# Graph attention in a GNN and feed-forward kernel: rows of four edge slots per node, the left side added by the gathering DMA, partial rows merged at the end

### What is the reference?

```python
def _L1_gnn_ref(x, edge_index, rms_w, W_down, Wl, Wr, att, W_up):
    N = 2500
    E = 40000
    IN = 1024
    HID = 256
    H = 4
    D = HID // H
    OUT = 1024
    EPS = 1e-06
    NEG_SLOPE = 0.2
    n = x.shape[0]
    ms = jnp.mean(jnp.square(x), axis=-1, keepdims=True)
    x = x * jax.lax.rsqrt(ms + EPS) * rms_w
    x = x @ W_down
    loop = jnp.arange(n, dtype=edge_index.dtype)
    src = jnp.concatenate([edge_index[0], loop])
    dst = jnp.concatenate([edge_index[1], loop])
    xl = (x @ Wl).reshape(n, H, D)
    xr = (x @ Wr).reshape(n, H, D)
    msg = xl[src] + xr[dst]
    act = jnp.where(msg > 0, msg, NEG_SLOPE * msg)
    e = jnp.einsum('ehd,hd->eh', act, att)
    m = jax.ops.segment_max(e, dst, num_segments=n)
    p = jnp.exp(e - m[dst])
    denom = jax.ops.segment_sum(p, dst, num_segments=n)
    alpha = p / (denom[dst] + 1e-16)
    out = jax.ops.segment_sum(alpha[..., None] * xl[src], dst, num_segments=n)
    out = out.reshape(n, HID)
    return out @ W_up
...
    x = x + _L0_gnn_ref(_layernorm(x, axis=-1), edge_weight, L0_gnn_bias, edge_index)
    x = x + _L0_ffn_ref(_layernorm(x, axis=-1)[None], ...)[0]
    x = x + _L1_gnn_ref(_layernorm(x, axis=-1), edge_index, ...)
    x = x + _L1_ffn_ref(_layernorm(x, axis=-1)[None], ...)[0]
```

### What was edited?

A row is now one lane of a group and holds four edge slots that all belong to one node; each node has as many rows as its edges and self loop need, rounded up, in 49 groups of 128 rows. The place of every edge is counted: a new stage `rank_edges` between routing and the experts counts edges per node and looks up each edge's base place, `run_experts` compares edges with their neighbours for the rank inside a block, and GpSimd scatters 160 columns of edges and 10 of self loops into the table. `attention_inputs` finds the node of each row, makes one-hot matrices for all groups, and adds four columns with the linear part of the scores to the left and right rows. In `attend` TensorE makes the right side once per row, ScalarE copies it to the four slots, and the indirect DMAs gather the left rows and add them to what the slots hold. The score, the best of four and the exponentials are then elementwise along the lane; TensorE sums four slots through the identity, and the sum and best of each row are kept. A new stage `merge_rows` finds the best score of each node by scans over the rows, fades the rows' sums and adds them into the nodes with one-hot matrices. The output stage subtracts the right side from the mean.

```diff
-NS = NG * SLOTS
+NG = 49
...
+HE = HD + NH
...
                     if n > 0:
                         sp.wait_ge(quantiser.done, unit_number["thin", n - 1] + 1)
                     sp.dma_start(raw_thin[:], q_down[n * P:(n + 1) * P, :]).then_inc(thin_here, 16)
+            sp.wait_ge(halves_stored, 32)
...
-            edge_link(nc.vector.memset(e.all_one[:], 1.0))
-            edge_link(nc.vector.tensor_scalar(bucket_i, raw.dst[:], 7, None, ALU.arith_shift_right))
...
-                                           ALU.mult, ALU.add).then_inc(edges_counted, 1)
-            dve.wait_ge(edges_counted, 1)
...
+            def take_edges():
+
+                dve.wait_ge(nodes_turned, 1)
+                turned_edges = small_ps[0:RP, 128:128 + 2 * RK].rearrange("p (n k) -> p n k", n=2)
+                nc.vector.tensor_copy(raw.node[:], turned_edges[:, 0, :])
+                edge_link(nc.vector.tensor_copy(turned_i[:], turned_edges))
+                edge_link(nc.vector.tensor_copy(raw.entry[:].rearrange("p k v -> p v k")[:, ::-1, :], turned_i))
+                edge_link(nc.vector.tensor_scalar(turned_i[:, 1, :], turned_i[:, 0, :], 7, None, ALU.arith_shift_right))
...
+def rank_edges(nc, c, raw, lo_rows, sent):
+
...
+        @block.vector
+        def _(dve):
+            link = Link(dve, step)
+            nc.vector.tensor_tensor(hi_hot[:], spread(raw.hi[:], 2, HIS), spread(c.iota[0:RP, 0:HIS], 1, RK),
+                                    ALU.is_equal).then_inc(hi_hots, 1)
...
+            for b in range(RBLOCKS):
+                after(dve, counted, b - 1)
+                nc.vector.tensor_tensor(lo_hot[:, b % 2, :, :], spread(raw.lo[:, b * RB:(b + 1) * RB], 2, P),
+                                        spread(c.iota[0:RP, 0:P], 1, RB), ALU.is_equal).then_inc(lo_hots, 1)
+
...
+            link(nc.vector.tensor_tensor_scan(flat(so_far[:]), c.ones[:, 0:1].broadcast_to([P, CELLS]), flat(counts[:]),
+                                              0.0, ALU.mult, ALU.add))
...
+            dve.wait_ge(rows_summed, 1)
...
+            link(nc.vector.tensor_tensor(so_far[:], so_far[:], spread(offset[:], 2, RK), ALU.add))
+            link(nc.vector.tensor_copy(place_i[:, 0, :], flat(so_far[:])))
+            link(nc.vector.tensor_scalar(place_i[:, 1, :], place_i[:, 0, :], 8, None, ALU.arith_shift_right))
+            link(nc.vector.tensor_copy(place[:, :, 0, :].rearrange("p k h -> p h k"), place_i[:, 1, :].rearrange("p (h k) -> p h k", h=HIS)))
+            link(nc.vector.tensor_scalar(place_i[:, 0, :], place_i[:, 0, :], 255, None, ALU.bitwise_and))
+            nc.vector.tensor_copy(place[:, :, 1, :].rearrange("p k h -> p h k"), place_i[:, 0, :].rearrange("p (h k) -> p h k", h=HIS)
+                                  ).then_inc(places_ready, 1)
+
+            def turn(b):
+                dve.wait_ge(row_here[b % 2], 16 * (b // 2 + 1))
+                after(dve, found_ready, b - 1)
+                nc.vector.tensor_scalar(lo_turned[:, b % 2, :], lo_row[:, b % 2, :], c.part[:, 0:1], None, ALU.is_equal
+                                        ).then_inc(lo_turns, 1)
+
+            def pick(b):
+                mine = slice(b * RB, (b + 1) * RB)
+                dve.wait_ge(found_ready, b + 1)
+                after(dve, picks, 2 * (b - 1))
+                nc.vector.tensor_tensor(picked[:, b % 2, :, :, :],
+                                        found_ps[0:RP, b % 2, 0:RB * 2 * HIS].rearrange("p (k v h) -> p k v h", k=RB, v=2),
+                                        spread(hi_hot[:, mine, :], 2, 2), ALU.mult).then_inc(picks, 1)
+                dve.wait_ge(picks, 2 * b + 1)
+                nc.vector.tensor_reduce(found[:, b % 2, :, :], picked[:, b % 2, :, :, :], AX.X, ALU.add).then_inc(picks, 1)
+                dve.wait_ge(picks, 2 * b + 2)
+                nc.vector.scalar_tensor_tensor(raw.base[:, mine], found[:, b % 2, :, 0], 256.0, found[:, b % 2, :, 1], ALU.mult, ALU.add)
+
+            turn(0)
+            for b in range(RBLOCKS):
+                if b + 1 < RBLOCKS:
+                    turn(b + 1)
+                pick(b)
+
...
+                               ).then_inc(node_row_here[b % 2], 16)
+            pool.wait_ge(addressed, 1)
+            for k in range(RK):
+                pool.indirect_dma_start(out=table, out_offset=bass.IndirectOffsetOnAxis(ap=address[0:RP, k:k + 1], axis=0),
+                                        in_=raw.entry[:, k, :], in_offset=None).then_inc(table_filled, 16)
+            for h in range(HIS):
...
+            def compare_block(b):
+
+                rank = Link(dve, rank_step)
+                rank.count = 2 * b + 2
+                mine = slice(b * RB, (b + 1) * RB)
+                dve.wait_ge(node_row_here[b % 2], 16 * (b // 2 + 1))
+                after(dve, compared, b)
+                rank(nc.vector.tensor_tensor(same[:], node_row[:, b % 2, :].rearrange("p (k e) -> p k e", k=RB),
+                                             spread(raw.node[:, mine], 2, RP), ALU.is_equal))
+                rank(nc.vector.tensor_tensor(same[:], same[:], spread(earlier[:], 1, RB), ALU.mult))
+                nc.vector.tensor_reduce(position[0:RP, mine], same[:], AX.X, ALU.add).then_inc(compared, 1)
+
...
+            def take(t, j):
                 dve.wait_ge(sided, t + 1)
-                nc.vector.tensor_scalar(both[:, bass.ds(t, 1), :], sides_ps[:, j:j + 1, :], 1.0, None, ALU.mult).then_inc(sides_taken, 1)
-
+                sides_now = sides_ps[:, j, :].rearrange("p (s f) -> p s f", s=2)
+                nc.vector.tensor_copy(both[:, t, :, 0:HD], sides_now).then_inc(sides_taken, 1)
                 dve.wait_ge(sides_taken, t + 1)
+                nc.vector.tensor_tensor(linear[:, j, :, :], both[:, t, :, 0:HD], spread(low_att[:], 1, 2), ALU.mult).then_inc(linears, 1)
+                dve.wait_ge(linears, 2 * t + 1)
+                nc.vector.tensor_reduce(both[:, t, :, HD:HE], linear[:, j, :, :].rearrange("p s (h d) -> p s h d", h=NH), AX.X, ALU.add
+                                        ).then_inc(linears, 1)
...
+            def match_rows():
+
+                dve.wait_ge(broadcast, 16)
+                for side in range(2):
+                    nc.vector.tensor_scalar(row.hot[:, side, :], row_lanes, float(side * P), c.part[:, 0:1], ALU.subtract, ALU.is_equal)
+
+            find_rows()
...
-def attend(nc, c, left_rows, both, right_parts, best, total):
-
-
-
-
-
...
-                rest = score_rest[:, j, :]
-                step(nc.gpsimd.tensor_tensor(score_parts[:, j, 0, :], score[:, j, :], c.ones[:, 0:GH], ALU.mult))
-                step(nc.gpsimd.tensor_tensor(rest, score[:, j, :], score_parts[:, j, 0, :], ALU.subtract))
...
+                    pool.indirect_dma_start(out=z[:, g % ZB, k, :], out_offset=None, in_=left_rows,
+                                            in_offset=bass.IndirectOffsetOnAxis(ap=c.table[:, g, k, 0:1], axis=0),
+                                            compute_op=ALU.add).then_inc(here[g % ZB], 16)
+
+        @block.scalar
+        def _(act):
+            def begin(g):
+                act.wait_ge(rights, g + 1)
+
+                after(act, values, g - ZB + 1)
+                nc.scalar.copy(z[:, g % ZB, :, :], spread(right_ps[:, g % 2, 0:HE], 1, SLOTS)).then_inc(begun, 1)
+
+            def exponentials(g):
+                act.wait_ge(scored, g + 1)
+
+                after(act, sums, g - VB + 1)
+                nc.scalar.activation(value[:, g % VB, :, :, HW], score[:, g % VB, :, :], ACT.Exp).then_inc(exps, 1)
+
+            def take_sums(g):
+                act.wait_ge(sums, g + 1)
+                nc.scalar.copy(row.sums[:, g, :], sum_ps[:, g % 2, 0:NH * HW1]).then_inc(taken, 1)
+
+            for g in range(3):
+                begin(g)
...
+            STEPS = 4
+
+            def score_edges(g):
+                link = Link(dve, step)
+                link.count = g * STEPS
+                mine = z[:, g % ZB, :, :]
+                dve.wait_ge(here[g % ZB], (g // ZB + 1) * SLOTS * 16)
+                link(nc.vector.scalar_tensor_tensor(weighted[:], mine[:, :, 0:HD], 0.0, spread(c.high_att[:], 1, SLOTS), ALU.max, ALU.mult))
+
+                after(dve, exps, g - VB + 1)
+                now = score[:, g % VB, :, :]
+                link(nc.vector.tensor_reduce(now, weighted[:].rearrange("p k (h d) -> p k h d", h=NH), AX.X, ALU.add))
+                link(nc.vector.tensor_tensor(now, now, mine[:, :, HD:HE], ALU.add))
+                link(nc.vector.tensor_reduce(row.best[:, g, :], now.rearrange("p k h -> p h k"), AX.X, ALU.max))
+                nc.vector.tensor_tensor(now, now, spread(row.best[:, g, :], 1, SLOTS), ALU.subtract).then_inc(scored, 1)
+
+            def make_values(g):
+                dve.wait_ge(exps, g + 1)
+                after(dve, sums, g - VB + 1)
+                mine = z[:, g % ZB, :, 0:HD].rearrange("p k (h d) -> p k h d", h=NH)
```

(228 more changed lines are left out.)

645 lines of the change are left out of this document (338 added, 307 removed).

### What does the profiler show before the change?

How to read it: one execution, slowest core, us unless ns; L and a number is a source line. 1 busy time by engine, 2 the same in 40 slices (tenths; PEclk the granted TensorE clock), 3 DMA queues, 4 the chain that set the end, 5 groups by cost and what they waited for, 6 DMA issues and landing times. The chain is left out here.

```text
span 1822.9 us, 25309 instructions
## 1 busy us (share of the span) xinstructions
PE 1493.4 (82%) x6811; PEld 918.9 (50%) x6861; DVE 1129.6 (62%) x2293; ACT 613.1 (34%) x1855; POOL 839.7 (46%) x1041
## 2 busy tenths in 40 slices
PE   2577766699992999999994757998999999679998
PEld 1566644344462444444443644666666666345554
DVE  8896334389961111112114857899888989379895
ACT  1367665301110000000001214666666667311110
POOL 2267667621103777672002337777777776000000
PEclk9888888899995999999997988999999999689999
DMA  8000000132215866666203212212222133200001
GB/s 322 1 1 1 1 1 1 40 116 58 67 28 184 297 220 222 213 209 218 102 23 118 72 45 61 58 58 57 54 57 58 58 53 40 110 9 12 35 23 44
DMA packets 61126, 152.41 MB, mean 84 GB/s; under 512 B 15737, under 2 KB 26992, under 8 KB 60918
## 3 DMA queue, kind: packets, MB, share of 16 engines
q1 hardware_dynamic: 28950, 91.81, 14.0%
q0 software_dynamic: 17664, 37.51, 8.9%
q10 hardware_dynamic: 14432, 22.16, 3.7%
HBM read 116.83 MB, written 34.43 MB: 83 GB/s over the span
## 5 line engine op out<-in xcount | busy, mean ns | idle before, releaser
L1124 PE MATMUL hidden_ps<-ixing_and_expert_weights,token_turned 128*128 x544 | 238.4, 596 | 0.4 <-issue 0.3
L1453 POOL DMA_INDIRECT left_of_edge<-left_rows,gather_index x200 | 192.3, 962 | 86.6 <-issue 47.2
L1082 POOL DMA_INDIRECT edge_rows<-edge_row,address x160 | 188.5, 1178 | 80.7 <-issue 67.9
L431 POOL TENSOR_TENSOR mix<-mix,ixing_and_expert_weights 128x256 f32 x224 | 162.4, 725 | 78.3 <-POOL mix L431 50.9
L692 PE MATMUL slot_product<-ixing_and_expert_weights 128*128 128x256 f32 x448 | 137.7, 455 | 73.6 <-ACT ixing_and_expert_weights L619 70.7
L1556 ACT ACTIVATE edge_value<-left_of_edge,edge_value 128x64 f32<-128x64 f32 x800 | 195.8, 336 | 0.1
L1198 DVE TENSOR_TENSOR expert_hidden<-hidden_ps,expert_bias 128x512 f32<-128x512 f32 x17 | 11.8, 691 | 260.1 <-PE hidden_ps L1124 260.1
L1124 PEld LDWEIGHTS hidden_ps<-ixing_and_expert_weights,token_turned 128*128 128x128 f32 x544 | 102.8, 192 | 124.2 <-issue 124.2
L692 PEld LDWEIGHTS slot_product<-ixing_and_expert_weights 128*128 128x128 f32 x448 | 95.2, 225 | 110.5 <-ACT ixing_and_expert_weights L611 57.8
L879 PE MATMUL node_product<-mix,ixing_and_expert_weights 128*128 128x512 f32 x320 | 143.8, 605 | 6.0 <-PEq L99 6.0
L1488 DVE TENSOR_REDUCE slot_best<-score_spread_ps 128x4 f32<-128x512 f32 x200 | 136.6, 684 | 4.7 <-PE score_spread_ps L1613 4.6
(11 more groups left out here) (320 smaller groups left out, 2701.8 us busy)
## 6 DMA issues: line engine op xcount, KB each, us to landing
ixing_and_expert_weights<-in_L_ffn_w SPq DMA_DIRECT2D x8, 4096.0 KB, 16.8
expert_weight<-in_L_ffn_w SPq DMA_DIRECT2D x8, 2048.0 KB, 9.9
token_rows<-mix SPq DMA_DIRECT2D x17, 512.0 KB, 14.0
slot_token<-token_rows ACTq DMA_DIRECT2D x17, 512.0 KB, 3.7
expert_rows<-expert_result ACTq DMA_DIRECT2D x17, 512.0 KB, 6.1
expert_bias<-in_L_ffn_b SPq DMA_DIRECT2D x16, 512.0 KB, 16.3
x_nodes<-in_x SPq DMA_DIRECT2D x9, 512.0 KB
out<-x_nodes SPq DMA_DIRECT2D x9, 512.0 KB
```

What stands on the lines that cost most here:

```text
L431: nc.gpsimd.tensor_tensor(mine, mine, sums[:, g // 2 % 2, g % 2:g % 2 + 1, :], ALU.add).then_inc(added, 1)
L1082: pool.indirect_dma_start(out=edge_rows, out_offset=bass.IndirectOffsetOnAxis(ap=raw.address[:, j:j + 1], axis=0), in_=raw.row[:, j, :], i ...
L1124: ins = pe.matmul(hidden_ps[:, j, cols], token_turned[:, j, k, :], weight1[:, buffer, k, cols], start=(k == 0), stop=(k == KT - 1))
L1453: pool.indirect_dma_start(out=left[:, j, k, :], out_offset=None, in_=left_rows, in_offset=bass.IndirectOffsetOnAxis(ap=index[:, j, k:k + 1 ...
```

### How long did it take before?

| | us |
|---|---|
| median of 3 runs | 1823.4 (1822.96 to 1824.21) |
| profiled execution, its own time | 1824.89 |
| its span in the profile | 1822.9 |
| busy in it: TensorE | 1493.4 |
| VectorE | 1129.6 |
| GpSimd | 839.7 |
| ScalarE | 613.1 |

### What did the forecast say?

GpSimd's gathers were to bound attention (-240 us); with ranking +65, merging +92, inputs +10, mixing -5, and output, experts' comparisons and barriers +12, the sum was -66: 1757 us, range 1695 to 1860.

### Did it help?

Run time went up by 3.6%.

| | us |
|---|---|
| before, median of 4 runs | 1823.81 (1822.96 to 1825.16) |
| after, median of 4 runs | 1887.54 (1883.53 to 1895.09) |
| ratio, after to before | 1.0359, 95% interval 1.0331 to 1.0388 |
| span of the profiled execution after | 1881.8 |

A forecast was written before the change was run, and what follows sets the result against it.

The forecast's parts named there:

- that step: In attention, four gathers per group at 0.96 us plus 0.31 us issue, 5.1 us; about 265 us with filling, so -240.
- GpSimd sets the pace there: In attention, GpSimd's 5.1 us per group exceeds VectorE's about 4.4 us and TensorE's about 3 us.
- three passes: In attention, VectorE's passes over 1024 elements per group, about 1.21 us each, like the score sum.
- The serial bookkeeping: Outside attention's main work, all new bookkeeping is serial: ranking +65, merging +92, attention inputs +10 us.
- Ranking: Between token sends and experts: one-hot blocks 23, passes 22, turning and picking 35 us, some 15 hidden; +65.
- the mixing ahead of it: Before ranking, the edge count leaves the mixing, giving -5 us.
- turning and picking: In ranking, ten blocks of it take 35 us.
- the overlap with the token sends: At ranking's start, some 15 us of the ranking hide under the token sends.
- Merging: After attention: scans and transposes 25, first fade 5, 49 additions with their one-hots about 62 us; +92.
- The inputs: Attention inputs gain row finding and matching on a VectorE busy for 82 of 116 us: +10 us.
- The scatter of the edges into their table: During the experts, 170 x 1.48 us after the addresses; should just end under the experts.
- The strongest way to slower: In attention, accumulating gathers read their target; at 1.75 rather than 1.27 us each, +94 us, 1851 us; slower overall 0.27.

### Why was the prediction wrong?

The kernel was forecast 66 us faster and came out 64 us slower, 1887.5 against 1823.8 us.

**The main cause is the price of the accumulating gather.** The prediction took a gather of the new attention stage at the price of the plain ones of the kernel before, 0.96 us and 0.31 us of issue, so 5.1 us per group and 265 us for the stage. An indirect DMA that adds to its target kept GpSimd 1.55 us (median), not 0.95, with rows of 1040 and of 1024 B alike. GpSimd issues 196 of them back to back, it is the engine that sets the pace, and so every tenth of a microsecond counts 196 times: 0.60 x 196 = 118 us. With plain copies in place of the additions, and nothing else changed (the messages then lack their right side), the kernel took 1790.0 us, 0.980 of before, instead of 1887.5 us; with rows cut to 1024 B but still added it stayed at 1889.4 us. The copies gave back 98 us and not 118, because with them VectorE held gathers up for 46 us in all, where it was 29 us with the additions.

**The second part is VectorE holding gathers up, which the sum left out.** A gather that starts while VectorE multiplies messages and weights, both in SBUF, ends 1.42 us after that instruction does, whenever in it the gather started. This happens to nearly one gather per group, 43 of them, and (1.694 - 1.548) x 196 = 29 us went there; with the weights read from PSUM instead, the mean gather fell to 1.55 us and the kernel to 1861.2 us. The Trainium skill, page "SBUF — State Buffer", section "Who interferes with whom", says that a VectorE instruction with two SBUF inputs contends with a GpSimd instruction that reads SBUF, and that one with at most one SBUF input, outside the two-port modes, does not. By that rule the product could hold back a gather, whose indices lie in SBUF, and the score's reduction could not; the trace agrees with both: the 43 gathers that start inside the product took 2.06 us or more, the 44 that start inside the reduction 1.55 to 1.57 us.

**Both together are the whole error of that step.** (1.694 - 0.962) x 196 = 143 us; the attention stage was forecast 240 us shorter and came out 97 us shorter. The claim that GpSimd sets the pace there held: it was gathering or issuing for 391 of the stage's 406 us, and VectorE, whose three passes measured 1.22 us each as forecast, stood idle for 197 us waiting for gathered rows.

**The serial bookkeeping was sized about right, with errors that cancel.** Forecast were +174 us for everything outside the attention stage, and the starts of the stages in the two traces give +156. Ranking (the new stage that counts out the place of every edge) and the mixing ahead of it together: +60 forecast, +63.3 measured. Ranking itself ran 70 us, from 571 to 641, not 80: turning and picking took 24 us, not 35, and the one-hot blocks and the passes over 1600 elements came out close to the forecast, at 22 and 23 us. But the overlap with the token sends that was counted as 15 us hardly existed: a barrier of all engines ends routing, and VectorE got past it 5.9 us after GpSimd had issued the last send, so that only the landing of the sends can be covered. Two lines of the timeline after, the last send and the first instruction of the ranking, with 18.8 us of idle time in front of it:

```profile
564.10 0.96 POOL L842 DMA_INDIRECT token_rows<-ixing_and_expert_weights,token_place  x1 [0.31 <-issue]
...
570.92 1.83 DVE L1114 TENSOR_TENSOR hi_hot<-edge_tile,iota 125x1600 bf16<-125x1600 f32 x1 [18.82 <-PEq L102]
```

Merging: +92 forecast, +80.9 measured; the chain of scans and transposes took 16 us, not 25. The inputs gained 5 us instead of 10. The scatter of the edges into their table, forecast to end just under the experts, overshot them: the last expert product ends at about 1031 us, the last scatter at 1040.7 us, and the next stage begins only after the table has been read back, at 1047.5 us. That is 16.5 us behind the last product, where it was 4.9 us before, and makes most of the +12.8 us of the expert stage. The 170 scatters took 267 us, not the 252 us of 170 x 1.48: the price left out pauses of several microseconds that the row it came from already held (67.9 us of issue for 160 scatters, 0.42 us each and not 0.30). Three lines from the timeline after:

```profile
1031.14 0.69 DVE L1409 TENSOR_TENSOR expert_result<-result_ps,expert_bias 128x512 f32<-128x512 f32 x1 [2.60 <-PE result_ps L1333]
...
1042.16 0.61 POOL L1275 DMA_DIRECT2D table<-edge_table  x1 [1.42 <-DMA edge_table<-self_entry,edge_position_i]
...
1047.55 0.09 POOL L1535 MEMSET projecting_minus_half<- 128x1 f32 x1 [4.78 <-POOLq L102]
```

**The strongest way to slower was the right one.** It named the accumulating gather, with 1.75 us in place of 1.27 us (issue included; no row gave the 1.75) and 1851 us; it measured 2.0 us and 1887.5 us. Even at 1.75 us the range would have held. The failing step is the gather's price of 0.96 us in the sum for the attention stage, which measured 1.69 us. An operation which appears in no row of the kernel before was priced like its nearest relative and its doubt put into a chance of 0.27, while the kernel's gain of 66 us was smaller than the doubt: 66 / 196 = 0.34 us per gather was enough to turn the sign.

What stays open: how the change would do with plain gathers and the right side added on another engine was not tried; the runs with plain gathers leave that addition out, so their 1790 us lacks its price. What GpSimd does in the 0.60 us that an addition costs is not shown; four times as many packets go with it, 128 and not 32, but no run separates the two. The output stage became 6 us shorter with the same 650 products: TensorE was busy 206 us in it instead of 211, at a granted clock of 0.97 instead of 0.95. Why the clock was higher no run tests.

### What carries over to other kernels?

Folding an addition into an indirect DMA takes it from other engines and, in these runs, charges it to GpSimd; where GpSimd already issues gathers back to back, the whole surcharge, here 0.60 us per DMA, lies on the critical path. Before a forecast rests on an operation that no row of the trace shows, work out how much dearer it may be before the sign turns, and if that is a small share of its price, do not count on the gain. In these runs GpSimd's gathers were held up beside VectorE instructions with two inputs from SBUF and not beside those with one; here the small operand, the weights, could be put into PSUM for one more short ScalarE instruction per group, and that was worth 26 us.

### What did the runs show of the hardware?

- An indirect gather of 128 rows keeps GpSimd for 0.948 us as a copy and 1.548 us as an addition (medians), the same with rows of 1024 and 1040 B. The first one of the stage, with no other in flight, took 1.64 us with the addition and 1.04 us as a copy, so a queue that is full is not the reason.
- Plain gathers of 128 rows travel as about 32 packets of 4 KB, accumulating ones as 128 packets of 1 KB, each with 16 small packets besides. The DMA engines' share roughly doubles, while the rate of bytes is 57 GB/s before and 65 GB/s after: the queue (packets, MB, share) before the change, from 1082 to 1530 us, and after, from 1160 to 1560 us,

```profile
q0 software_dynamic: 9385, 25.66, 25.6%
```

```profile
q0 software_dynamic: 28224, 26.10, 52.5%
```

- A gather that starts under a VectorE instruction with two SBUF inputs (until shortly before its end) ends a fixed time after that instruction, 1.42 us with the addition and 0.82 us without; scalar_tensor_tensor held gathers back like tensor_tensor, a reduction did not, and a product with one input in PSUM did not.
